# Attention context of two heads in one PSUM bank by 64-column matmuls, with the weight sums by separate 32-column matmuls

## The diff under test

The context matmul of each head uses the 64 columns of its values as weights, the first head at column position 0 and the second at 64, so that both write one bank `C0`. The sums are made by further matmuls with 32 columns of ones at four column positions (head, and parity of the key tile) into the bank `DEN`; in the first block of a pair zero matmuls clear the strips that the diagonal leaves unwritten. Per block, ScalarE copies `DEN` out, one 128x128 matmul with `comb` adds the two parities and broadcasts to 64 partitions a head, one Ln and one Exp on 128 partitions make the reciprocals, and one multiplication normalises both heads. This comes at step 0 of the next block, behind its first exponential.

```diff
         ceb = sb("ceb", [128, 1024], BF16)
         rct = sb("rct", [128, 2048], BF16)
-        rcb2 = [rct[0:1, 0:512], rct[0:1, 512:1024]]
-        rcbf2 = [rct[64:65, 0:1024].bitcast(F32), rct[64:65, 1024:2048].bitcast(F32)]
+        ctx_sb = ceb[:, 0:512]
+        den_sb = ceb[:, 512:1024]
+        lnb = rct[:, 0:1024].bitcast(F32)
+        rcb = den_sb
         bvs = rct[0:1, 1024:2048]
...
         Qg = SCR[:, 0:S]
         Kg = SCR[:, S:2 * S]
-        VT_COLS = nJT * 130
-        VT_HALF = VT_COLS + 64
-        Vt2 = [SCR[:, 2 * S + h * VT_HALF: 2 * S + (h + 1) * VT_HALF] for h in range(2)]
-        base = 2 * S + 2 * VT_HALF
+        VT_COLS = nJT * 128
+        Vt2 = [SCR[:, 2 * S + h * VT_COLS: 2 * S + (h + 1) * VT_COLS] for h in range(2)]
+        base = 2 * S + 2 * VT_COLS
         rsc_a = SCR[:, base:base + CH]
...
         wk_sl = SCR[:, base + 9216:base + 10240]
         wv_sl = SCR[:, base + 10240:base + 12288]
-        assert base + 12288 <= 28928
+        comb = SCR[:, base + 12288:base + 12416]
+        ones32 = SCR[:, base + 12416:base + 12448]
+        zero32 = SCR[:, base + 12448:base + 12480]
+        assert base + 12480 <= 28928
 
...
         S6 = pst("S6", [128, 3072])
         C0 = pst("C0", [128, 512])
-        C1 = pst("C1", [128, 512])
-        CC = [C0, C1]
+        DEN = pst("DEN", [128, 512])
+        CC = [C0, DEN]
         S6_bf = S6.bitcast(BF16)
...
                 te.wait_ge(d_wv, 32 * (g // 2 + 1))
                 if g:
-                    te.wait_ge(a_lnd, n_fin(g - 1, nIT - 1, 1))
+                    te.wait_ge(v_ceb, n_fin(g - 1, nIT - 1))
+                    te.wait_ge(a_den, n_fin(g - 1, nIT - 1))
                 for jt in range(nJT):
...
                     mm(reg, onesr, bvs[:, g * 128:(g + 2) * 128], False, True).then_inc(p_v, 1)
 
-            def broadcast_sums(g, it):
-                for h in range(2):
-                    te.wait_ge(a_rc, n_fin(g, it, h))
-                    mm(CC[h][0:64, 0:512], onesr[0:1, 0:64], rcb2[h], True, True).then_inc(p_bc, 1)
+            def combine_sums(g, it):
+                te.wait_ge(a_den, n_fin(g, it))
+                mm(DEN, comb, den_sb, True, True).then_inc(p_bc, 1)
 
...
                                 if i == len(gr[gk]) - 1:
                                     t.then_inc(p_s[h], 1)
-                        if k == 1 and (g or it):
-                            broadcast_sums(*((g, it - 1) if it else (g - 1, nIT - 1)))
-                        for h, gk in ((0, k - 1), (1, k - 2)):
-                            if not 0 <= gk <= last:
-                                continue
+                        if k == 0 and (g or it):
+                            combine_sums(*((g, it - 1) if it else (g - 1, nIT - 1)))
+                        ready = [(h, gk) for h, gk in ((0, k - 1), (1, k - 2)) if 0 <= gk <= last]
+                        P = Pslot[(k - 1) % 2]
+                        for h, gk in ready:
                             if gk == 0 and (g or it):
-                                te.wait_ge(v_cn, n_fin(g, it, h) - 2)
+                                te.wait_ge(v_ceb, n_fin(g, it) - 1)
+                                te.wait_ge(a_lnd, n_fin(g, it) - 1)
                             if gk == last:
-                                te.wait_ge(v_tri, n_fin(g, it, h))
+                                te.wait_ge(v_tri, n_tri(g, it, h))
                             else:
                                 te.wait_ge(a_e, n_e[g, it, h, gk])
-                            P = Pslot[(k - 1) % 2]
-                            for i, (jt, w, r, off) in enumerate(gr[gk]):
-                                t = mm(CC[h][:, r:r + w],
-                                       Vt[:, jt * 130 + 65 * h: jt * 130 + 65 * h + 128],
-                                       P[:, h * 1536 + off: h * 1536 + off + w],
-                                       gk == 0 and i == 0, gk == last and i == 3)
-                            if gk == last:
-                                t.then_inc(p_cx, 1)
+                        tiles = [(h, gk, i) for i in range(4) for h, gk in ready if i < len(gr[gk])]
+                        for h, gk, i in tiles:
+                            jt, w, r, off = gr[gk][i]
+                            mm(C0[64 * h:64 * h + 64, r:r + w],
+                               Vt[:, jt * 128 + 64 * h: jt * 128 + 64 * h + 64],
+                               P[:, h * 1536 + off: h * 1536 + off + w],
+                               gk == 0 and i == 0, gk == last and i == 3, tile_position=(0, 64 * h))
+                        for h, gk, i in tiles:
+                            jt, w, r, off = gr[gk][i]
+                            st = 64 * h + 32 * (jt % 2)
+                            if it == 0 and i == 0:
+                                mm(DEN[st + 32:st + 64, :], zero32, P[:, h * 1536:h * 1536 + 512],
+                                   True, False, tile_position=(0, st + 32))
+                            t = mm(DEN[st:st + 32, r:r + w], ones32,
+                                   P[:, h * 1536 + off: h * 1536 + off + w],
+                                   gk == 0 and i < 2 and (it > 0 or i == 0),
+                                   gk == last and i >= 2, tile_position=(0, st))
+                        if k == last + 2:
+                            t.then_inc(p_cx, 1)
 
...
                     project_v(g)
                 attention(g)
-            broadcast_sums(NG - 1, nIT - 1)
+            combine_sums(NG - 1, nIT - 1)
             te.wait_ge(v_cn, n_fin_all)
...
                     no = g // 2 * nJT + jt
                     sc.wait_ge(p_v, no + 1)
-                    src = CC[jt % 2][:, 0:256].rearrange("p (h b c) -> p h b c", h=2, b=2, c=64)
                     for h in range(2):
-                        dst = Vt2[h][:, jt * 130: jt * 130 + 130].rearrange(
-                            "p (b c) -> p b c", b=2, c=65)
-                        sc.activation(dst[:, :, 0:64], src[:, h, :, :], AF.Copy).then_inc(a_v, 1)
-
-            def reciprocal_sums(g, it, h):
-                no = n_fin(g, it, h)
-                sc.wait_ge(v_ceb, no)
-                sc.activation(rcbf2[h], CC[h][64:65, :], AF.Ln).then_inc(a_lnd, 1)
+                        sc.activation(Vt2[h][:, jt * 128:(jt + 1) * 128],
+                                      CC[jt % 2][:, h * 128:(h + 1) * 128], AF.Copy).then_inc(a_v, 1)
+
+            def reciprocal_sums(g, it):
+                no = n_fin(g, it)
+                sc.wait_ge(p_bc, no)
+                if no > 1:
+                    sc.wait_ge(a_rc, no - 1)
+                sc.activation(lnb, DEN, AF.Ln).then_inc(a_lnd, 1)
                 sc.wait_ge(a_lnd, no)
-                if no > 2:
-                    sc.wait_ge(p_bc, no - 2)
-                sc.activation(rcb2[h], rcbf2[h], AF.Exp, scale=-1.0).then_inc(a_rc, 1)
+                sc.activation(rcb, lnb, AF.Exp, scale=-1.0).then_inc(a_rc, 1)
 
...
                                               S6[:, h * 1536:h * 1536 + w],
                                               AF.Exp, scale=0.125).then_inc(a_e, 1)
-                        for h, gk in ((0, k - 1), (1, k - 2)):
-                            if gk == last:
-                                reciprocal_sums(g, it, h)
+                        if k == 0 and (g or it):
+                            reciprocal_sums(*((g, it - 1) if it else (g - 1, nIT - 1)))
+                        if k == last + 2:
+                            no = n_fin(g, it)
+                            sc.wait_ge(p_cx, no)
+                            if no > 1:
+                                sc.wait_ge(v_cn, no - 1)
+                            sc.activation(den_sb, DEN, AF.Copy).then_inc(a_den, 1)
 
...
                     evict_v(g)
                 attention(g)
+            reciprocal_sums(NG - 1, nIT - 1)
 
...
 
             def normalise(g, it):
-                for h in range(2):
-                    no = n_fin(g, it, h)
-                    v.wait_ge(p_bc, no)
-                    v.tensor_mul(ctxT[64 * h:64 * h + 64, g * S + it * 512: g * S + (it + 1) * 512],
-                                 ceb[0:64, h * 512:(h + 1) * 512],
-                                 CC[h][0:64, 0:512]).then_inc(v_cn, 1)
+                no = n_fin(g, it)
+                v.wait_ge(a_rc, no)
+                v.wait_ge(v_ceb, no)
+                v.tensor_mul(ctxT[:, g * S + it * 512: g * S + (it + 1) * 512], ctx_sb, rcb).then_inc(v_cn, 1)
 
...
                                 t = v.tensor_mul(P[:, o:o + 128], P[:, o:o + 128], tri)
                             t.then_inc(v_tri, 1)
-                        if k == 1 and (g or it):
+                        if k == 0 and (g or it):
                             normalise(*((g, it - 1) if it else (g - 1, nIT - 1)))
-                        for h, gk in ((0, k - 1), (1, k - 2)):
-                            if gk != last:
-                                continue
```

(33 more changed lines are left out.)

## What the kernel has to compute

```python
xn = layernorm(x)
q, k, v = (heads(xn @ W.T + b) for W, b in ((Wq, bq), (Wk, bk), (Wv, bv)))
scores = where(causal, rope(q) @ rope(k).T / sqrt(64), -inf)
e = exp(scores - max(scores))
ctx = (e / (sum(e) + 1e-8)) @ v
s = ctx @ Wo.T + bo
g = silu((silu(xn @ wg.T) * (xn @ wu.T)) @ wd.T)     # wg, wu, wd: int / 127
x = x + s * g
```

## The kernel as it stood

| what | value |
|---|---|
| time, median of 3 | 4151.48 us (4151.04 to 4295.83) |
| profiled execution | 4149.07 us, span of its slowest core 4147.5 us |
| PE, ACT, DVE busy | 2785.3 us (67%), 1480.8 us (36%), 770.2 us (19%) |
| 240 to 2620 us (the pairs of heads) | granted TensorE clock 0.81 to 0.84 of full |
| 2620 to 4147 us (after them) | granted TensorE clock 0.93 |
| six-bank exponential, L442 | 224 instructions, 2731 ns each |
| chain that ended last | PE 45%, ACT 23%, DMA 11%, issue 10%, DVE 8% |

### Its profile

How to read it: one execution, slowest core, us unless ns; L and a number is a source line. 1 busy time by engine, 2 the same in 40 slices (tenths; PEclk the granted TensorE clock), 3 DMA queues, 4 the chain that set the end, 5 groups by cost and what they waited for, 6 DMA issues and landing times.

```text
span 4147.5 us, 38169 instructions; the slowest of 8 cores (4116.6 to 4147.5 us)
## 1 busy us (share of the span) xinstructions
PE 2785.3 (67%) x12800; PEld 1120.5 (27%) x12800; DVE 770.2 (19%) x1600; ACT 1480.8 (36%) x1475; POOL 185.7 (4%) x309
## 2 busy tenths in 40 slices
PE   1176646676656676656676666587878879797887
PEld 1131212231211231212231211233333334343333
DVE  3321031121131221221211310111111111111111
ACT  2226616526526446446356266211111111111111
POOL 0000010000010000000000000000000001010000
PEclk9987877888878988978878879799999899999999
DMA  4240040030040030030130000453443434343433
GB/s 121 73 49 1 1 53 1 4 45 0 5 49 0 16 34 1 16 39 0 28 44 0 21 0 1 89 136 112 126 132 102 137 107 142 107 140 112 132 120 116
DMA packets 208935, 250.06 MB, mean 60 GB/s; under 512 B 101584, under 2 KB 150736, under 8 KB 208112
## 3 DMA queue, kind: packets, MB, share of 16 engines
q0 software_dynamic: 99696, 79.79, 11.6%
q1 hardware_dynamic: 81408, 117.49, 8.9%
q10 hardware_dynamic: 27648, 50.34, 4.2%
HBM read 241.25 MB, written 35.65 MB: 67 GB/s over the span
## 4 chain that ended last, share of the span: by engine, by line
PE 45%; ACT 23%; DMA 11%; issue 10%; DVE 8%; SPq 3%; DVEq 0%; ACTq 0%; POOL 0%; POOLq 0%
PE S L209 34%; ACT SCR L442 12%; PE C L209 9%; ACT SCR L447 7%; DMA SCR<-wsc 5%; DMA SCR<-SCR 3%; SPq L652 3%; DMA SCR<-x 2%; ACT rct L427 1%; DVE SCR L548 1%; ACT xnT L480 1%; DVE SCR L558 1%; DVE SCR L560 1%; ACT ctxT L411 1%; DVE ctxT L566 1%
## 5 line engine op out<-in xcount | busy, mean ns | idle before, releaser
L209 PE MATMUL S<-xnT,SCR 128*128 128x512 bf16 x5248 | 1283.7, 396 | 270.1 <-DVE SCR L548 134.8
L209 PE MATMUL S<-SCR 64*128 64x512 bf16 (+3 forms) x2304 | 439.0, 435 | 604.5 <-ACT SCR L442 273.5
L209 PEld LDWEIGHTS S<-xnT,SCR 128*128 128x128 bf16 x5248 | 516.4, 101 | 993.6 <-issue 481.4
L442 ACT ACTIVATE SCR<-S 128x3072 bf16<-128x3072 f32 x224 | 611.8, 2731 | 326.6 <-PE S L209 326.6
L209 PE MATMUL C<-SCR 128*128 128x512 bf16 (+3 forms) x2304 | 630.1, 413 | 124.3 <-DVE SCR L582 67.2
L447 ACT ACTIVATE SCR<-S 128x1536 bf16<-128x1536 f32 (+3 forms) x320 | 371.9, 1193 | 445.6 <-PE S L209 443.9
L209 PEld LDWEIGHTS S<-SCR 64*128 64x128 bf16 x2304 | 128.3, 101 | 916.5 <-issue 876.3
L502 ACT ACTIVATE xnT<-S 128x512 bf16<-128x512 f32 x192 | 114.7, 597 | 728.4 <-PE S L209 728.4
L209 PEld LDWEIGHTS C<-SCR 128*128 128x128 bf16 x2304 | 205.6, 105 | 523.4 <-issue 405.9
L582 DVE TENSOR_TENSOR SCR<-SCR,tri_s 128x128 bf16<-128x128 bf16 x512 | 80.9, 221 | 1233.1 <-ACT SCR L447 1233.1
L624 DVE TENSOR_TENSOR xnT<-xnT,S 128x512 bf16<-128x512 bf16 x192 | 132.2, 688 | 696.4 <-PE S L209 690.3
(11 more groups left out here) (60 smaller groups left out, 1090.1 us busy)
## 6 DMA issues: line engine op xcount, KB each, us to landing
SCR<-wsc SPq DMA_DIRECT2D x384, 128.0 KB, 2.5
SCR<-wsc ACTq DMA_DIRECT2D x192, 256.0 KB, 2.7
SCR<-wsc POOLq DMA_DIRECT2D x192, 256.0 KB, 3.0
ctxT<-x SPq DMA_DIRECT2D x32, 512.0 KB, 3.2
SCR<-SCR SPq DMA_DIRECT2D x256, 64.0 KB, 2.0
SCR<-x SPq DMA_DIRECT2D x32, 512.0 KB, 4.9
out<-SCR SPq DMA_DIRECT2D x32, 512.0 KB, 2.9
wsc<-wg_l POOLq DMA_DIRECT2D x24, 256.0 KB, 14.8
```

The source lines that it names most:

```text
L209: return te.matmul(out, w, x, start=start, stop=stop, skip_group_check=True, **kw)
L442: sc.activation(P[:, 0:3072], S6, AF.Exp, scale=0.125).then_inc(a_e, 1)
```

## Expected

Scores and exponentials were taken to bound the kernel inside a block, with the hand-over between blocks on the path. Hand-overs 62 us, clock perhaps 25, first blocks nothing or 10 less: 75 to 85 us saved, so 4075 us, range 4005 to 4170.

## Timing with the edit

New time over old: 0.9773, so faster.

The changed kernel takes 4057.83 us in the median (lowest 4055.49), the one before 4151.26 us: the ratio is 0.9773, with a 95% interval of 0.9751 to 0.9796, so about 93 us less. Of one kernel among the experiments, the one with the old matmuls and late reciprocals, only one execution was free of a disturbance that lowers the clock of one die, so its time stands without an interval, beside 4112 to 4121 us on the undisturbed die in four of its five other executions, and its waits are read on cores 4 to 7.

What follows compares the result with a forecast made beforehand.

Steps and rivals of the forecast that it cites:

- the cheaper context matmuls would be worth nothing: Inside a block: six context matmuls, 1.47 us, end under the 2.73 us exponential, so cheaper ones count for nothing.
- the column positions overlap: Context and ones matmuls inside a block: six of each need about five matmul slots where there were six, off the path.
- each hand-over saves about 1.1 us: Last exponential to next block's first: 1.8 us saved shrink to about 1.1; 62 us over 56 hand-overs inside pairs.
- the shorter idle stretch of TensorE would bring some first scores to full clock: Start of a block: with TensorE idle for less time, some first scores run at full clock, perhaps 25 us gained.
- block 0 of a pair loses its wait for the normalisation: First block of a pair: wait lost, but Ln and Exp come between its two exponentials; roughly nothing, or 10 us less gain.
- TensorE might fall to half clock in the steady loop: Six-bank exponentials: 224 wait 1.84 us instead of 1.21, 141 us more, about 4210 us; slower by over 2% given 0.11.

## Afterwards

### Why the prediction was right

Main cause: between two blocks ScalarE did four small activations of about 0.6 us each (two logarithms, two exponentials, for the reciprocals of the sums) ahead of the next block's first exponential. The change leaves one copy there and puts the other two, Ln and Exp for both heads together, into a gap where ScalarE waited for scores anyway. The hand-over, from a block's last exponential of scores to the next block's first, fell from 4.19 to 2.86 us; over 56 hand-overs the waits are 72 us shorter, of 89 us by which the attention became shorter. Both parts of the cause were shown. With Ln and Exp put back ahead of the first exponential, and every new matmul kept, the kernel took 4188 to 4212 us: the hand-over is then 4.66 us, since Ln waits there for the matmul that adds the sums. With Ln and Exp left behind it but issued twice, so that four stand there, it took 4176 to 4185 us. Each takes away more than the whole gain of 93 us.

The forecast was 4075 us, 76 us less than before, with a time within 2% of before a little likelier (0.47) than one faster by more (0.42); it came out faster by 2.3%. The terms added up to 77 to 87 us, written as 75 to 85; the attention became 89 us shorter.

- That the cheaper context matmuls would be worth nothing because they lie under the exponential: right, they are off the path. With the context matmuls of every step without a diagonal group doubled by zero weights the time did not rise but fell, to 4029.65 us. That it could be counted as zero was not quite right: the lower clock came into mid-block, +13.9 us in the waits of 136 exponentials, and the doubling took these back (165.4 us, against 165.1 before the change), with some 22 us more in other waits. That points to the lighter work as what brought the lower clock there, and not to the column positions, of which the doubled kernel has more.
- That the column positions overlap, so that twelve matmuls need five slots in place of six: the overlap was right, the saving less than half of a slot. Six context matmuls took 0.84 us where they had taken 1.47, six ones matmuls 0.61 us; together they took 1.38 us, 0.09 less than the 1.47 of six slots (0.25 a slot).
- That each hand-over saves about 1.1 us (three activations fewer, 1.8 us, less 0.7 for the ones matmuls), 62 us in all: right in mechanism and in the mean, 54.9 us over the 48 hand-overs into blocks 2 to 7, 1.14 us each. The typical one saved more, 1.33 us: from start to start the four activations had taken 0.69 us each, so three fewer are worth 2.05, and the copy starts 0.74 us later than the first logarithm did (2.16 against 1.42 us after the last exponential). The mean is lower because some hand-overs of the change took up to 4.5 us, with the granted clock down to 0.50 in them. So the figure of 1.1 came out in part by chance: more was saved than counted, and the clock took some of it back. Into a pair's second block it is 17.3 / 8 = 2.2 us.
- That the shorter idle stretch of TensorE would bring some first scores to full clock, 25 us: the waits ahead of the second and the third exponential fell from 1.84 to 1.21 us in the median and by 43 us in all; less the 14 us in mid-block, 29 us remain. That this balance came near a figure put as "perhaps" is luck. The reason given was incomplete. When the old kernel did its reciprocals late, TensorE idled only 1.80 us ahead of the second scores (3.6 us before), and these ran at full clock in 104 of 192 cases where none had; but the granted clock fell to 0.50 behind them, and all 192 third scores still ran at 1.2 GHz, with waits of 1.84 us. The length of that one idle stretch does not settle it; what else does was not separated.
- That block 0 of a pair loses its wait for the normalisation of the pair before but gets Ln and Exp between its two exponentials, nothing or 10 us in sum: right. Ln and Exp cost 8.8 us there. The wait lost (3.02 us of TensorE ahead of the context matmuls of one such block on core 3) shows in the hand-over behind it, whose 17.3 us are 8.5 more than eight savings of 1.1.
- That TensorE might fall to half clock in the steady loop, 141 us more: the direction was real in mid-block, where 22 of the 136 exponentials on core 3 waited 1.7 us or more (none before), but the size was a tenth, 13.9 us.

How the 93 us divide between order and number: the old kernel with its four activations merely moved behind the first exponential took 4112.29 us, 39 us less than before, in one execution. The changed kernel with four activations in that place took 4176 to 4185 us, 64 to 73 us more than that. So with as many small activations the new matmuls and sums lose time here: the hand-over is longer (2.86 us at best against 2.43), block 0 has activations in its way that the old kernel did elsewhere, and the waits in mid-block grow. The two activations fewer, 118 to 128 us, pay for this and leave the rest of the gain. They come from having the sums of both heads on 128 partitions. For that the column positions are the means; TensorE's time they save is not the gain.

The Trainium skill, page "TensorE: Matmul & The Clock Gate", Part 1 on the clock gate, says that the gate is set by how busy TensorE has been recently. The runs agree: from 1330 us to the end of the attention, on core 3, the granted clock was 0.81 with the two activations issued twice, 0.86 in the change and 0.92 with the doubled context matmuls, at 3.8, 4.0 and 4.8 matmuls in a microsecond. Only the last adds work; in the first the same matmuls stand in a longer time.

### What to carry to other kernels

At a seam between two blocks, list what the bounding engine does between its last large instruction and its next one, and move behind the next one all that this does not need; then measure how wide the gap behind it is, since two small activations fitted there and four cost the whole gain. What stays ahead must not wait for another engine in between: three activations with a matmul among them took longer there (4.66 us) than four without (4.19). Read cheaper matmuls under a longer exponential as idle time, not as gain, and look at the granted clock afterwards: the loop whose scores stand on the path may get slower because TensorE does less, as the mid-block steps did here by 13.9 us.

### What was not expected of the hardware

- Matmuls that add zero made the kernel 28 us faster than the change (4029.65 against 4057.83 us), with a granted clock of 0.92 in place of 0.86 in the attention.
- Matmuls of two column positions overlapped although all of one position were issued ahead of the other: six still took 0.84 us. In a diagonal step of that kernel on core 3 the order issued was 512, 384, 128, 256 columns of the first head and then 512, 512 of the second; the records start 512-column ones at 2416.002 and 2416.015 and the 384-column one at 2416.427. So the second head's first matmul started ahead of the first head's second.
- Six ones matmuls at four column positions took 0.61 us at full clock; the context's six at two positions 0.84 us, and six context matmuls with 128 columns had taken 1.47 us.
